# Expert tiles loaded with their rows turned, instead of turned on TensorE

## What was changed

The loads of the experts' tiles become DMA transposes: a tile arrives with its 512 columns on the partitions, four chunks of 128 x 128, straight into `xT`, which now has eight buffers. The eight columns with the row's numbers move from columns 512 to 519 to columns 450 to 457, inside the last chunk, and a row of `x_rows` is 512 columns wide. So the numbers arrive turned as well: for a routed tile TensorE transposes the last chunk alone, and VectorE copies eight of its columns to `xin`. W1's matmuls wait for the load itself. In `ffn` the plain store takes the whole row, and VectorE waits for it before it writes the numbers. SyncE reads the places of two tiles from one word, and takes them apart with shifts; a load waits until the W1 matmuls of the tile eight before have read the buffer.

```diff
@@ -55,10 +55,10 @@
 RT = SLOTS // P + (E - 2)
 SHARED_FIRST = 8
 CHUNKS = 4
-META = CHUNKS * P
-XW = META + 2 * TOPK + 2
+XW = CHUNKS * P
 HI1 = D - P
 LO, HIS, ONES = P, P + D, P + D + 2 * (D - P)
+META = ONES + 2
 PACKED = ((0, 0, P), (0, 1, P), (1, 0, P), (2, 2, P), (3, 3, HI1 + 2))
 PI = float(np.pi)
 PRIME = 4
@@ -1308,8 +1308,8 @@
                 for half in range(2):
                     i = j * 2 + half
                     sp.wait_ge(s.f_lo, done(i))
-                    sp.dma_start(v.x_rows[bass.ds(i * (G * P), G * P), 0:META].rearrange("(b p) d -> p b d", p=P),
-                                 xp[:, half, :, 0:META]).then_inc(f_store[half], 16)
+                    sp.dma_start(v.x_rows[bass.ds(i * (G * P), G * P), :].rearrange("(b p) d -> p b d", p=P),
+                                 xp[:, half]).then_inc(f_store[half], 16)
             for store in f_store:
                 sp.wait_ge(store, dma_done(NG // 2 - 1))
 
...
@@ -1606,7 +1606,7 @@
                 dve.tensor_scalar(sc[:], SC.rearrange("p (b e) -> p b e", b=G), 1.0 / WS, None,
                                   ALU.mult).then_inc(s.f_score, 1)
 
-            def choose(i, half):
+            def choose(i, half, j):
 
                 dve.wait_ge(s.f_score, done(i))
                 dve.tensor_copy(v.scores[:, bass.ds(i * G, G), :], sc[:]).then_inc(s.f_keep, 1)
@@ -1618,6 +1618,7 @@
                 dve.wait_ge(s.f_idx, done(i, G, G - 1))
                 pick = picked[:]
                 dve.tensor_scalar(pick, idx8[:, :, 0:TOPK], 1.0, None, ALU.add).then_inc(s.f_pick, 1)
+                dve.wait_ge(f_store[half], dma_done(j))
                 dve.tensor_copy(xp[:, half, :, META + TOPK:META + 2 * TOPK], home[:, bass.ds(i * G, G), :])
                 dve.tensor_copy(v.score3[:, bass.ds(i * G, G), :], top8[:, :, 0:TOPK]).then_inc(s.f_keep, 1)
                 dve.wait_ge(s.f_pick, done(i))
...
@@ -1728,7 +1729,8 @@
         e_row = sbuf(ctx, "e_row", [1, TURNS * W + W])
         packs_f = sbuf(ctx, "packs_f", [1, TURNS, 2])
         packs = sbuf(ctx, "packs", [1, TURNS, 2], I32)
-        r_of = sbuf(ctx, "r_of", [1, TILES], I32)
+        r_of = sbuf(ctx, "r_of", [1, TILES // 2, 2])
+        r_pack = sbuf(ctx, "r_pack", [1, TILES // 2], I32)
         e_all = sbuf(ctx, "e_all", [P, TILES])
         count = sbuf(ctx, "count", [P, E])
         count_i = sbuf(ctx, "count_i", [P, E], I32)
@@ -1743,13 +1745,13 @@
         pad_f = sbuf(ctx, "pad_f", [P, E])
         pad_i = sbuf(ctx, "pad_i", [P, E], I32)
         zero = sbuf(ctx, "zero", [P, XW], F16)
-        xin = sbuf(ctx, "xin", [P, W, XW], F16)
+        xin = sbuf(ctx, "xin", [P, W, 2 * TOPK + 2], F16)
         hot = sbuf(ctx, "ehot", [P, W, TOPK])
         dest_f = sbuf(ctx, "dest_f", [P, W])
         spilt = sbuf(ctx, "spilt", [P, W])
         spills = sbuf(ctx, "spills", [P, TILES])
         dest_i = sbuf(ctx, "dest_i", [P, W], I32)
-        xT = sbuf(ctx, "exT", [P, 2, CHUNKS, P], F16)
+        xT = sbuf(ctx, "exT", [P, W, CHUNKS, P], F16)
         h = sbuf(ctx, "h", [P, 2, FH])
         hp = sbuf(ctx, "hp", [P, 2, 2, FH], F16)
         hT = sbuf(ctx, "hT", [P, 2, 2, FH], F16)
...
...
@@ -1843,6 +1845,18 @@
                 if t < NT:
                     sp.dma_start(yk[:, t % YBUF], y_of[t * P:(t + 1) * P]).then_inc(c_in[t % YBUF], 16)
 
+            rows_at = {}
+
+            def load_rows(pair):
+
+                _, values = nc.values_load_multi_w_load_instructions(
+                    r_pack[0:1, at(pair)], engines=[mybir.EngineType.SP], min_val=0, max_val=1024 ** 2 - 1,
+                    skip_runtime_bounds_check_because="two places of tiles, each below 1 + 16 * 33")
+                for j in range(2):
+                    row = sp.snap(((values[0] >> (10 * j)) & 1023) << 7)
+                    rows_at[j] = nc.s_assert_within(
+                        row, 0, E * REGION, skip_runtime_bounds_check_because="each place is below 1 + 16 * 33")
+
             def step(tile):
                 if tile(0):
                     n, k, turn = tile(0)
@@ -1850,14 +1864,12 @@
                         bias_rows()
                         sp.wait_ge(s.t_ok, 1)
                         sp.wait_ge(s.t_padded, E * 16)
-                    row = sp.value_load(r_of[0:1, at(n)], min_val=0, max_val=E * REGION)
-
-                    if not is_shared(n) and not (isinstance(n, int) and n < 2 * W):
-                        wait_alone(sp, s.e_dest, done(turn - 2, 2, k // 4))
+                    if tile.slot % 2 == 0:
+                        load_rows(tile.turn * (W // 2) + tile.slot // 2)
                     if not (isinstance(n, int) and n < W):
-                        sp.wait_ge(s.e_xT, done(n) - W)
-                    width = META if is_shared(n) else XW
-                    sp.dma_start(xin[:, k, 0:width], v.x_rows[bass.ds(row, P), 0:width]).then_inc(e_in[k], 16)
+                        wait_alone(sp, s.e_h, done(n) - W)
+                    sp.dma_start(xT[:, k], v.x_rows[bass.ds(rows_at[tile.slot % 2], P), :],
+                                 transpose=True).then_inc(e_in[k], 16)
 
                 if tile.now is not None and tile.now >= FETCH_FROM:
                     if tile.now == FETCH_FROM:
@@ -1974,24 +1986,21 @@
                     load_pack(tile.turn, tile.slot // 3)
                 if tile.now in (2 * W, 2 * W + 4):
                     turn_stack((tile.now - 2 * W) // 4)
-                if tile(0):
+                if tile(0) and not is_shared(tile(0)[0]):
 
                     n, k, turn = tile(0)
                     pe.wait_ge(e_in[k], dma_done(turn))
-                    pe.wait_ge(s.e_xTs, done(n) - 1)
-                    for c in range(CHUNKS):
-                        mm = pe.transpose(half_bank(XT, META)[:, c * P:(c + 1) * P], xin[:, k, c * P:(c + 1) * P],
-                                          v.ident16[:])
-                    mm.then_inc(s.e_xT, 1)
+                    pe.wait_ge(s.e_meta, done(n - SHARED_FIRST) - 1)
+                    pe.transpose(half_bank(MT, P), xT[:, k, CHUNKS - 1, :], v.ident16[:]).then_inc(s.e_mT, 1)
                 if tile(1):
 
                     n, k, turn = tile(1)
                     m = k % 2
                     w = expert(v.W1, tile, 1).rearrange("p o a n -> p (o a) n")
-                    pe.wait_ge(s.e_xTs, done(n))
+                    pe.wait_ge(e_in[k], dma_done(turn))
                     pe.wait_ge(s.e_gelu, done(n) - 2)
                     for j, (c, b, rows) in enumerate(PACKED):
-                        mm = pe.matmul(HP[m][:, 0:FH], xT[0:rows, m, c, :], w[0:rows, b, :],
+                        mm = pe.matmul(HP[m][:, 0:FH], xT[0:rows, k, c, :], w[0:rows, b, :],
                                        start=(j == 0), stop=(j == len(PACKED) - 1))
                     mm.then_inc(s.e_h, 1)
                 if tile(3):
@@ -2096,10 +2105,16 @@
                 ins.then_inc(s.t_chain, 1)
                 dve.wait_ge(s.t_chain, n_link[0])
 
+            r_flat = r_of[:].rearrange("p n k -> p (n k)")
+
+            def pack_rows(first, last):
+                two = slice(first // 2, last // 2)
+                link(dve.scalar_tensor_tensor(r_pack[:, two], r_of[:, two, 1], 1024.0, r_of[:, two, 0], ALU.mult, ALU.add))
+
             link(dve.memset(e_row[:], 0.0))
             for at_tile, first, n in ((0, 0, SHARED_FIRST), (LAST, SHARED_FIRST, NT - SHARED_FIRST)):
-                link(dve.tensor_scalar(r_of[:, at_tile:at_tile + n], v.rows[0:1, first:first + n], float(P), None,
-                                       ALU.mult))
+                link(dve.tensor_copy(r_flat[:, at_tile:at_tile + n], v.rows[0:1, first:first + n]))
+                pack_rows(at_tile, at_tile + n)
             dve.sem_inc(s.t_shared, 1)
 
             dve.wait_ge(s.t_cnt, 1)
@@ -2141,7 +2156,8 @@
                 both = e_row[:, j + W - 8:j + W - 8 + TURNS * W].rearrange("p (q w) -> p q w", w=W)[:, :, 0:6:5]
                 link(dve.scalar_tensor_tensor(packs_f[:], packs_f[:], 16.0, both, ALU.mult, ALU.add))
             link(dve.tensor_copy(packs[:], packs_f[:]))
-            link(dve.tensor_copy(r_of[:, SHARED_FIRST:LAST], SIDE[0:1, P:P + RT]))
+            link(dve.tensor_scalar(r_flat[:, SHARED_FIRST:LAST], SIDE[0:1, P:P + RT], 1.0 / P, None, ALU.mult))
+            pack_rows(SHARED_FIRST, LAST)
             dve.sem_inc(s.t_ok, 1)
             link(dve.tensor_copy(e_all[:, SHARED_FIRST:LAST], SIDE[:, 256:256 + RT]))
             dve.sem_inc(s.t_all, 1)
@@ -2165,15 +2181,14 @@
                     count = min(LAST - n, 4)
                 first = k
                 mine = slice(k, k + count)
-                for j in range(count):
-                    dve.wait_ge(e_in[k + j], dma_done(turn))
+                dve.wait_ge(s.e_meta, done(n + count - 1 - SHARED_FIRST))
                 nth = 2 * (turn - 1) + k // 4
                 if not (isinstance(n, int) and n < 2 * W):
                     for j in range(count):
```

(25 more changed lines are left out.)

## The computation

```python
def _L0_ffn_ref(x, gate_w, gate_b, fc1_w, fc1_b, ln_w, ln_b, fc2_w, fc2_b):
    E = 16; K_SHARED = 1; K_ROUTE = 3; LN_EPS = 1e-05
    ...
    xf = x.reshape(T, D)
    scores = xf @ gate_w + gate_b
    scores = scores.at[:, :K_SHARED].set(NEG_INF)
    probs = jax.nn.softmax(scores, axis=-1)
    topv, topi = jax.lax.top_k(probs, K_ROUTE)
    combine = jnp.zeros((T, E), xf.dtype)
    combine = combine.at[jnp.arange(T)[:, None], topi].add(topv)
    combine = combine.at[:, :K_SHARED].add(1.0)
    h = jnp.einsum('td,edh->eth', xf, fc1_w) + fc1_b[:, None, :]
    h = jax.nn.gelu(h, approximate=False)
    mu = h.mean(-1, keepdims=True)
    var = h.var(-1, keepdims=True)
    h = (h - mu) * jax.lax.rsqrt(var + LN_EPS) * ln_w[:, None, :] + ln_b[:, None, :]
    y = jnp.einsum('eth,ehd->etd', h, fc2_w) + fc2_b[:, None, :]
    out = jnp.einsum('te,etd->td', combine, y)
    return out.reshape(S, B, D)

h = _L0_tok_ref(...)                       # 4 x 1024 tokens of 192 columns
h = h + _L0_attn_ref(_layernorm(h), ...)   # attention and a gated feed-forward layer
h = h + _L0_ffn_ref(_layernorm(h), ...)    # 16 experts: one shared by all tokens, three chosen per token
```

## Where the time went without the edit

| what | before |
|---|---|
| median of 3 runs | 1109.83 us (1104.68 to 1114.73) |
| the profiled execution, its own time | 1118.31 us |
| span of the profiled execution | 1116.6 us |
| TensorE matmuls busy | 878.4 us (79%) |
| TensorE weight loads busy | 631.4 us (57%) |
| VectorE busy | 798.6 us (72%) |
| ScalarE busy | 596.1 us (53%) |
| GpSimd busy | 697.3 us (62%) |
| mean granted TensorE clock | 0.903 of full speed |
| HBM traffic | 71 GB/s over the span |

### Profiler output for the unedited kernel

How to read it: one execution, slowest core, us unless ns; L and a number is a source line. 1 busy time by engine, 2 the same in 40 slices (tenths; PEclk the granted TensorE clock), 3 DMA queues, 4 the chain that set the end, 5 groups by cost and what they waited for, 6 DMA issues and landing times. The chain is left out here.

```text
span 1116.6 us, 29042 instructions
## 1 busy us (share of the span) xinstructions
PE 878.4 (79%) x7781; PEld 631.4 (57%) x7782; DVE 798.6 (72%) x2398; ACT 596.1 (53%) x1348; POOL 697.3 (62%) x960
## 2 busy tenths in 40 slices
PE   3788746888888888758988940589999999999872
PEld 1455534766776667626555530366666666667651
DVE  3677765888888888546877850687887777777983
ACT  1576633444444444356566520367666666667873
POOL 6566425777777777310677674636667667667695
PEclk9676676999999999769999965699999999999997
DMA  7941000000000000010232231423222322333683
GB/s 194 233 126 22 13 1 1 3 0 0 0 0 0 0 0 0 1 43 21 79 123 104 87 131 70 126 57 92 78 84 86 96 83 86 96 88 105 192 245 91
DMA packets 72575, 79.79 MB, mean 71 GB/s; under 512 B 12410, under 2 KB 66006, under 8 KB 72502
## 3 DMA queue, kind: packets, MB, share of 16 engines
q1 hardware_dynamic: 59386, 49.96, 16.3%
q0 software_dynamic: 12256, 28.89, 8.0%
q10 hardware_dynamic: 860, 0.08, 0.1%
HBM read 45.76 MB, written 33.06 MB: 71 GB/s over the span
## 5 line engine op out<-in xcount | busy, mean ns | idle before, releaser
L2007 PE MATMUL bank<-W,hT 128*128 (+1 forms) x1278 | 151.7, 251 | 18.4 <-issue 8.3
L2007 PEld LDWEIGHTS bank<-W,hT 128*128 128x128 f16 x1278 | 107.3, 97 | 73.6 <-issue 40.0
L1994 PE MATMUL bank<-W,exT 128*128 (+3 forms) x710 | 141.9, 331 | 0.6
L946 POOL TENSOR_TENSOR rn<-ms,neghalf 128x24 f32<-128x24 f32 x32 | 133.3, 4167 | 3.4 <-POOL ms L943 1.4
L1920 POOL DMA_INDIRECT y_tok<-y,dest_i x110 | 116.9, 1063 | 21.6 <-issue 21.6
L2256 DVE BATCH_NORM_STATS2 est<-h 128x6 f32<-128x384 f32 x142 | 79.2, 558 | 54.7 <-ACT h L2057 52.1
L1348 POOL DMA_INDIRECT x_rows<-xp,slot_i x96 | 95.7, 997 | 35.1 <-issue 27.6
L2057 ACT ACTIVATE h<-bank 128x384 f32<-128x384 f32 x142 | 69.5, 489 | 66.9 <-PE bank L1994 61.4
L2065 ACT ACTIVATE hT<-bank 128x384 f16<-128x384 f16 x142 | 69.5, 489 | 52.1 <-PE bank L2027 49.3
L1467 PE MATMUL bank<-xnT,w 96*128 96x512 f16 x384 | 87.9, 388 | 2.0 <-ACT xnT L1440 2.0
L1916 POOL TENSOR_TENSOR ers<-eva,neghalf 128x1 f32<-128x1 f32 x142 | 79.9, 563 | 11.8
(11 more groups left out here) (329 smaller groups left out, 2097.1 us busy)
## 6 DMA issues: line engine op xcount, KB each, us to landing
xin<-x_rows SPq DMA_DIRECT2D x110, 130.0 KB, 2.1
x1buf<-y_tok SPq DMA_DIRECT2D x32, 288.0 KB, 4.1
x_rows<-xp SPq DMA_DIRECT2D x8, 512.0 KB, 3.1
xin<-x_rows SPq DMA_DIRECT2D x32, 128.0 KB, 2.9
W<-in_L_ffn_fc_w SPq DMA_DIRECT2D x14, 288.0 KB, 5.6
out<-hbuf SPq DMA_DIRECT2D x32, 96.0 KB, 2.8
W<-in_L_ffn_fc_w SPq DMA_DIRECT2D x14, 192.0 KB, 4.7
W<-in_L_ffn_fc_w SPq DMA_DIRECT2D x28, 96.0 KB, 4.9
```

What stands on the lines that cost most here:

```text
L946: pool.tensor_tensor(rn[:], ms[:], v.neghalf[:, 0:NQ], ALU.pow).then_inc(s.a_rn, 1)
L1994: mm = pe.matmul(HP[m][:, 0:FH], xT[0:rows, m, c, :], w[0:rows, b, :], start=(j == 0), stop=(j == len(PACKED) - 1))
L2007: mm = pe.matmul(YP[m][:, 0:D], hT[:, m, a, c * P:(c + 1) * P], w[:, b, c, :], start=(j == 0 and c == 0), stop=(j == 2 and c == FK - 1))
```

## Forecast, written ahead of the run

TensorE was taken as the limit: 32 us from routed tiles plus 4 from shared ones, less 3 for gaps opening elsewhere, made 33 us off 1109.8. That gave 1077 us, with a range of 1062 to 1120.

## On the chip

Change in run time: -0.84%.

Over twenty runs of each, the changed kernel takes 1103.22 us in the median (1096.74 to 1110.37) and the kernel before 1113.72 us (1104.68 to 1120.1). The ratio is 0.9916, 95% interval 0.9891 to 0.9942: faster by 0.8%, about 9 us, where 33 us were forecast.

A forecast was written before the change was run, and what follows sets the result against it.

The forecast's parts named there:

- A transpose costs TensorE 0.098 us, so a routed tile gets 0.29 us shorter: In the 110 routed tiles, three of four input transposes go, at 0.098 us of TensorE each: 32 us gained in all.
- TensorE is the limit: busy 95.92 of 100 us: From 900 to 1000 us TensorE bounds the kernel, busy 95.92 us at full clock, against 75.45 for VectorE.
- VectorE isn't the limit: In routed tiles, VectorE's 408 ns copy shrinks to eight columns, which was counted as no gain.
- The stretch of shared tiles gives 4 us: Where TensorE is busy 56.77 of 60 us, 24 shared tiles lose four transposes each: 9 us at most, 4 counted.
- Only the loads' throughput can cost: On the DMA side, eight buffers cover more than 15 us of latency, so slower landing of turning loads costs nothing.
- The rival that was priced at 1185 us: Turning loads occupy DMA engines over five times as long, setting about 3.3 us a tile; slower by over 1%: 0.22.

## Afterwards

### Why the prediction was wrong

**Outcome.** The forecast was 1077 us, 33 us below the 1109.8 us before, with a range of 1062 to 1120. The kernel took 1103.22 us, 0.8% less than before, about 9 us. The time lies in the range, but the forecast gain was over three times the measured one, and a change within 1% had been given a chance of 0.12. That some gain came is in part luck: it came from a place that the forecast had put at nothing.

**Main cause.** The gain came from VectorE, and almost none of it from the removed transposes. In the stretch of the 110 routed tiles the kernel gained 8.5 us (291.48 to 282.94 us). With the transposes put back on TensorE and the turning loads kept, 1.2 us of that went away again. With VectorE's 512-column copy back as well, another 2.7 us. With VectorE's old waits back as well (the loads of four tiles ahead of their destinations, the W1 matmuls ahead of each copy), another 4.4 us, and the stretch took 291.26 us, as before the change. What got shorter is one step of VectorE in eight tiles, from 1.78 to 1.18 us; there gelu's result had waited 0.77 us for VectorE, and waits 0.38 us now.

**"A transpose costs TensorE 0.098 us, so a routed tile gets 0.29 us shorter."** This is the step that failed, twice over. First, 0.098 us was the busy time of four transposes divided by four. A lone one is busy 0.22 us and four 0.39 us, so three fewer are worth 0.17 us: a transpose behind another one starts 0.056 us after it, and the one that stays keeps the rest. Second, not even that was gained: with the three back, 110 routed tiles took 284.18 us instead of 282.94, 0.011 us a tile. In eight tiles the extra transposes took 1.36 us between their own starts, and the stretches from the last transpose to W1 and from W1 to W2 got 0.71 and 0.49 us shorter. In such stretches TensorE waits for other engines or works through its own queue. The weights of a routed tile lie at an address known only at run time, and ten register instructions a tile work it out in that queue: a W2 matmul with one ahead starts 0.124 us after the last, one without 0.082 us. With the weights at a fixed address, the changed kernel became 0.29 us a tile faster (eight tiles 20.21 to 17.89 us, whole kernel 0.9673 of the time before). How the hidden time divides between the queue and the waits for other engines wasn't separated.

**"TensorE is the limit: busy 95.92 of 100 us."** True of the engine, wrong of the array. A matmul's record is 220 to 330 ns long and the next one starts 56 to 163 ns after it, so a pause of 0.04 us between W2 matmuls, or one of over 0.1 us ahead of W1, vanishes under the records. The share fell only to 94.12 after the change, and gave no sign of which part of TensorE was full.

**"VectorE isn't the limit"; the shorter copy was put down for nothing.** Its share of 75% was read as slack. But twice in eight tiles it works out the destinations of four tiles. In one of these two steps it was occupied for 1.78 us from one normalisation to the next without waiting for gelu, whose result lay ready for 0.77 us. The copy cut from 512 columns to eight and the dropped waits made this step 1.18 us. The start of W1 followed: from the tile of this step to the next 2.82 us before, 2.42 after, and 2.79 with transposes, copy and waits back. The other step, 2.3 us long, stayed as it was.

**"The stretch of shared tiles gives 4 us."** It gave nothing: from the first shared tile behind the routed ones to the end 90.15 us before, 90.60 after. The first fourteen of these tiles took 1.4 us less, and the last ten gave it back: from W1 of tile 132 to W1 of tile 141 33.64 us, against 31.25 before. TensorE had less to do, and waited for ScalarE, which waited for the rows that are read back for the merge; DMA engines were 75% busy from 1000 to 1060 us. SyncE, which issues the tiles' loads and the merge's transfers in one queue, was nearly full (its instructions cover 89% of that time): a turning load holds it for 1.2 us, and the issues of nine tiles took 36.66 us, against 33.66 before and 33.38 with plain loads in the changed kernel. With plain loads the end still came only 0.5 us earlier. With the transposes back this stretch took 94.44 us; they need a load a step earlier than W1, and TensorE waited 19.3 us in all for loads there. The kernel before needs its loads as early and took 90.15 us with plain ones, but how much of the 94.44 us the turning makes isn't shown, since no run has the transposes back with plain loads.

**"Only the loads' throughput can cost."** In the routed stretch neither throughput nor landing did. In the last ten tiles the time that a load holds SyncE, which the forecast hadn't considered, cost W1 3.9 us (33.64 us against 29.75 with plain loads), though hardly the end. A turning load of 128 KB took 0.59 us of all sixteen engines against 0.50 and landed in 2.6 us against 2.1; with plain loads in its place the changed kernel had the same 20.21 us for eight tiles and a ratio of 0.9909 against 0.9916. The rival that was priced at 1185 us needed over five times the engines' time of a plain load; it was 1.2 times that of the kernel before, and 1.3 times that of a plain load of the same size (0.46 us). The Trainium skill, Advanced Engine Details and Errata, X-Bar Transpose (TRN2), says that transposing DMAs are as fast as regular ones; the trace comes near to that at this size and rate but not all the way, with 0.1 us more of the engines, 0.5 us more to land, and 1.19 us of SyncE to issue where a plain load takes 0.33.

**Left open.** The three terms were put back in one order; the copy alone, without the transposes, cost 3.0 us instead of 2.7, so they add up nearly but not exactly. The waits were never put back without the other two. What made the stretch from the last scatter to the first routed tile 1.2 us longer (15.88 to 17.07 us) wasn't isolated. The kernel with plain loads has it too. TensorE was granted 1.2 GHz instead of 2.4 for 3.3 us of that stretch before and for 8.2 us after (mean granted clock 0.90 and 0.76 of full speed), so a slower TensorE may be part of it. Behind tile 118 the mean was 0.89 before, 0.85 after and 0.83 with plain loads, and that last kernel took 90.07 us there all the same. The measured median fell by 10.5 us and the stages account for 6.9; the difference is within the interval.

### What to carry to other kernels

Before pricing what is taken from a busy engine, look at the starts of its instructions one after another, and at the register and semaphore instructions between them: if an address is computed at run time ahead of matmuls, or the engine waits for others, work of the array nearby can be hidden, and taking it away can give nearly nothing, as here 0.011 us for three transposes. Price the removal of repeats by the difference between a group of four and a group of one, not by a quarter of the group. An engine at 75% can be the limit in one step of every eight; compare the idle time ahead of the same instruction in ordinary steps and in the heavy one, and make the heavy one shorter, waits included. Do this for each heavy step by itself: of two that look alike, only one got shorter here, and the gain stood there. And count how long a new kind of transfer holds the engine that issues it, where other transfers stand in the same queue.

### What the hardware showed that was not expected

A register instruction in TensorE's queue is recorded as 46 ns, but ahead of W2 the weight load behind it starts 95 ns after its start; they widen five of the eight gaps between a tile's W2 matmuls by 0.042 us, 0.20 us in all. The Trainium skill, Perfetto Trace Analysis, Sequencer-only Instruction, says that the profiler reports only the execution of such an instruction, and neither its wait nor what follows it; the trace agrees, with half of the 95 ns unseen.

On VectorE, sixteen waits more in eight tiles cost 4.4 us over 110 tiles, 0.04 us a tile, though VectorE was idle for a quarter of the time. In the trace they are twelve register and semaphore instructions more (76 instead of 64 in eight tiles).

A turning load holds SyncE for 1.19 us, where a plain one holds it for 0.33 us. At one load in 2.5 us that cost nothing here; beside the merge's transfers it made the issues of nine tiles 36.66 us long instead of 33.38.
